# Latent attention: the wait for masked scores stands in front of the third output product, not the first

**Profile.** How to read it: one execution, slowest core, us unless ns; L and a number is a source line. 1 busy time by engine, 2 the same in 40 slices (tenths; PEclk the granted TensorE clock), 3 DMA queues, 4 the chain that set the end, 5 groups by cost and what they waited for, 6 DMA issues and landing times. The chain is left out here.

```text
span 2564.6 us, 40258 instructions
## 1 busy us (share of the span) xinstructions
PE 2220.3 (87%) x12222; PEld 1842.7 (72%) x12223; DVE 1460.1 (57%) x3143; ACT 1045.3 (41%) x2344; POOL 340.9 (13%) x462
## 2 busy tenths in 40 slices
PE   5788787489997769999999999997687999999996
PEld 4566665377775758888888888886475887887884
DVE  3654645676774647877777777776533224233345
ACT  3754737144443535444444443443423223233321
POOL 0100101343340310000000000000470000000024
PEclk9988899799998989999999999999798999999998
DMA  5341523300001011100001000001565114124136
GB/s 173 94 98 61 137 56 102 131 1 0 0 0 39 0 33 34 30 18 25 25 29 29 17 25 24 29 17 36 195 231 176 57 58 155 57 71 133 55 113 205
DMA packets 75031, 177.55 MB, mean 69 GB/s; under 512 B 9520, under 2 KB 25904, under 8 KB 71344
## 3 DMA queue, kind: packets, MB, share of 16 engines
q1 hardware_dynamic: 58816, 118.74, 15.1%
q0 software_dynamic: 16112, 57.68, 6.8%
HBM read 102.98 MB, written 49.28 MB: 59 GB/s over the span
## 5 line engine op out<-in xcount | busy, mean ns | idle before, releaser
L2350 PE MATMUL e_psum<-e_w_hi,e_xt_hi 128*128 (+1 forms) x560 | 227.8, 407 | 21.9 <-DVE e_xt_lo L2298 9.5
L2350 PE MATMUL e_psum<-e_w_hi,e_xt_lo 128*128 (+1 forms) x560 | 221.4, 395 | 0.0
L2350 PE MATMUL e_psum<-e_w_lo,e_xt_hi 128*128 (+1 forms) x560 | 220.6, 394 | 0.0
L2326 DVE TENSOR_TENSOR e_product<-e_gated,e_psum 128x512 f32<-128x512 f32 x70 | 48.1, 687 | 221.3 <-PE e_psum L2350 218.5
L366 DVE CUSTOM_DVE_ANT_0 a_masked<-a_psum,a_mask 128x256 f32<-128x256 f32 (+3 forms) x256 | 114.9, 486 | 103.4 <-PE a_psum L478 95.9
L1511 ACT ACTIVATE d_probs<-d_probs,d_low 128x128 f32<-128x128 f32 (+3 forms) x256 | 142.2, 556 | 76.9 <-DVE d_low L1599 76.9
L1628 DVE SCALAR_TENSOR_TENSOR x_res<-d_psum,d_rinv,x_res 128x512 f32<-128x512 f32 x256 | 172.7, 736 | 1.1 <-PE d_psum L1646 1.1
L490 PE MATMUL a_psum<-ident,a_probs 128*128 128x128 f32 x640 | 94.8, 303 | 65.3 <-DVE a_probs_t L381 40.4
L311 ACT ACTIVATE a_probs<-a_masked,a_low 128x256 f32<-128x256 f32 (+3 forms) x256 | 140.5, 561 | 8.9 <-DVE a_low L366 8.9
L2350 PEld LDWEIGHTS e_psum<-e_w_hi,e_xt_hi 128*128 128x128 f32 x560 | 106.7, 191 | 44.9 <-issue 14.0
L490 PEld LDWEIGHTS a_psum<-ident,a_probs 128*128 128x128 f32 x640 | 81.3, 156 | 77.9 <-ACT a_probs_t L287 49.2
(11 more groups left out here) (315 smaller groups left out, 6291.9 us busy)
## 6 DMA issues: line engine op xcount, KB each, us to landing
e_raw<-d_weights_dram POOLq DMA_DIRECT2D x27, 1024.0 KB, 7.1
e_xs<-slot_in SPq DMA_DIRECT2D x70, 256.0 KB, 2.7
slot_out<-e_ys SPq DMA_DIRECT2D x54, 256.0 KB, 2.0
slot_in<-zeros SPq DMA_DIRECT2D x4, 3328.0 KB, 15.9
head_raw<-c_heads_dram SPq DMA_DIRECT2D x16, 768.0 KB, 4.2
a_q_stack<-a_qk_hi SPq DMA_DIRECT2D x32, 256.0 KB, 3.7
a_xn<-b_weights_dram SPq DMA_DIRECT2D x8, 1024.0 KB, 7.8
b_raw<-b_weights_dram SPq DMA_DIRECT2D x8, 1024.0 KB, 4.9
```

The lines of the kernel that those rows point to most:

```text
L2326: dve.tensor_tensor(product[:], gated[:], psum[:, GATE_BANK, :], ALU.mult).then_inc(product_ready, 1)
L2350: ins = pe.matmul(out, a, c, start=first and i == 0, stop=last and i == 2)
```

**Timings so far.**

| what | value |
|---|---|
| median of three runs | 2572.63 us (2567.62 to 2581.85) |
| the profiled execution, its own time | 2566.62 us |
| its span | 2564.6 us |
| mean granted TensorE clock | 0.949 |
| TensorE matmul busy | 2220.3 us (87%) |
| VectorE busy | 1460.1 us (57%) |
| ScalarE busy | 1045.3 us (41%) |

**Reference program.**

```python
def _L1_attn_ref(hidden_states, Wq_a, q_norm_w, Wq_b, Wk_rope, Wkv_a, kv_norm_w, Wkv_b, Wo):
    ...
    scores = jnp.einsum('bqhd,bkhd->bhqk', qf, kf) * scale
    mask = jnp.tril(jnp.ones((T, T), dtype=bool))
    scores = jnp.where(mask[None, None], scores, jnp.finfo(scores.dtype).min)
    p = jax.nn.softmax(scores, axis=-1)
    o = jnp.einsum('bhqk,bkhd->bqhd', p, v)
    o = o.reshape(B, T, H * D_V) @ Wo
    return o
```

**Patch.** The wait for the four masked tiles of step s-1 is taken out of its place between the transposes and the output products. It stands inside the output products, in front of the third one, the first that writes a bank which held scores. In steps without output products it stays where it was. The first two products wait only for the low half of the mixed values.

```diff
@@ def outputs(o):
                 pe.wait_ge(o_lo_ready, o.count(1, 1))
                 slot = o.head.off % 2
                 for i, bank in enumerate(L_OUT_BANKS):
+                    if i == 2 and begun(o.back(-2)):
+
+                        pe.wait_ge(masked_ready, o.back(-2).count(TPB, TPB))
                     rows = slice(P * i, P * i + P)
                     three(psum[:, bank, :], o_hi[:, rows], o_lo[:, rows], wvo_hi[:, slot, :],
                           wvo_lo[:, slot, :], True, True).then_inc(out_ready, 1)
@@ def step(s):
                     if prepares(s, 3):
                         pe.wait_ge(wvo_lo_ready, nxt.count(1, 1))
                     turn(e)
-                if begun(n):
+                if begun(n) and not begun(o):
                     pe.wait_ge(masked_ready, n.count(TPB, TPB))
                 if begun(o):
                     if for_pair(s):
```

**After the run.** The edit saved 0.75% of the run time.

The changed kernel takes 2555.02 us, the median of six runs (2547.11 to 2560.56), against 2571.3 us (2567.62 to 2581.85, six runs) for the kernel before. The ratio is 0.9925, with a 95% interval of 0.9898 to 0.9952: 0.75% faster, or 19 us by the means of the runs (16 us between the medians), with 12 to 26 us inside the interval. The profiled executions differ by less, spans of 2564.6 us before and 2558.7 us after, since stages that the change does not touch took longer in the second one: step 3 starts 11 us later in it. So the attention stage is compared by itself. From the first transpose's weight load of step 3 to that of step 64, TensorE needs 787.41 us before and 766.23 us after: 21.2 us less.

What follows compares the result with a forecast made beforehand. The prediction took TensorE to bound the attention stage. Savings of 9.7 us (moved products), 3 us (clock) and 1 us (ordinary handover), with nothing added, summed to 13.7 us and a forecast of 2559 us, range 2548 to 2571.

Steps and rivals of the forecast that it cites:

- TensorE sets the pace: Latent attention, about 950 to 1785 us: TensorE is busy nearly throughout, so its gain carries to the end.
- Seven waits of 2.6 us: TensorE's waits for masked scores, 18.4 us in all: two output products fit into each, saving 9.7 us.
- A third of the clock's loss: Matmuls behind the seven waits: shorter idle avoids a third of the lower clock's cost, saving 3 us.
- 1 us for the ordinary handover: Ordinary steps: first output weight load starts 0.20 us behind the transposes; 1 us saved over the stage.
- The strongest way to the other side: Wait inside the outputs: third product's weights load only after it, 0.2 us in 64 steps, 12.8 us more, 2585 us.
- VectorE's own chain keeps part of the gain: Steps with the rotation: VectorE's chain may keep part of the gain, leaving about 2565 us.

Runs made afterwards that it cites:

- spare wait: The changed kernel with one more wait, always already met, in front of the first output product; 2562.11 us in its one run.

**Why the time fell, and where the prediction held and missed.**

The kernel became 0.75% faster (ratio 0.9925, 0.9898 to 0.9952), 2571.3 to 2555.02 us. In the attention stage, from step 3 to step 64, TensorE needs 766.23 us instead of 787.41, 21.2 us less. The main cause is in five steps, the first ones of the loop body after each jump back (the turns of the loop). VectorE stalls there, and TensorE waited 3.4 us each time for the masked scores. With the wait in front of the third product TensorE does two products in the meantime and waits 1.65 us, and its clock stays up behind the wait. That is 13.8 of the 21.2 us. With the new place in these steps alone, the stage got 14.95 us shorter and the kernel 0.44% faster (0.9939 to 0.9972); with it in all others alone, 7.84 us and 0.31% (0.9957 to 0.998).

The second part is the handover: the time from the first transpose's weight load to the first output product's, which every step has. In the kernel before it ended with the masked scores even in ordinary steps: 1.29 us in most, and 1.45 us in the 18 rotation steps (the second to fourth of each loop body, where TensorE also waits for the rotation of the queries). After the change it is 1.21 us in both.

The 21.2 us, by durations from the two traces:

- Two products inside the stall: six matmul starts 0.23 us apart, 1.4 us in each of five steps, 7.0 us.
- The clock: the twelve output matmuls' loads took 3.89 us in the mean before, and take 2.43 us in a step without a stall, 1.46 us in each of five steps, 7.3 us.
- The wait ends about 0.2 us sooner after the transposes' start, 1.0 us. The single steps scatter by as much (4.71 to 5.01 us before, 4.62 to 4.86 after), so this may be chance.
- The handover from the transposes to the outputs in the 56 other steps: 0.24 us in each of the 18 rotation steps, and 0.09 us in the mean of the 38 others, 7.7 us. Their other intervals take 0.3 us back.
- Given back: 0.3 us in each of the five, 1.5 us. TensorE reaches the projection for the next rotation sooner, and its weight load then waits 0.4 us for VectorE's first addition of an output product, which frees the bank (five waits, 2.0 us in all).

TensorE's seven waits for the masked scores in the kernel before, from its timeline (start, us, operation, idle before and what ended it):

```profile
956.33 0.50 PE L1646 MATMUL d_psum<-lat_hi,d_wp_hi 128*128 128x512 f32 x1 [0.90 <-DVE d_low L1599]
1036.74 0.49 PE L1646 MATMUL d_psum<-d_wvo_hi,d_o_hi 128*128 128x512 f32 x1 [0.28 <-DVE d_low L1599]
1141.34 0.51 PE L1646 MATMUL d_psum<-d_wvo_hi,d_o_hi 128*128 128x512 f32 x1 [3.53 <-DVE d_low L1599]
1247.51 0.79 PE L1646 MATMUL d_psum<-d_wvo_hi,d_o_hi 128*128 128x512 f32 x1 [3.46 <-DVE d_low L1599]
1353.37 0.79 PE L1646 MATMUL d_psum<-d_wvo_hi,d_o_hi 128*128 128x512 f32 x1 [3.24 <-DVE d_low L1599]
1459.43 0.79 PE L1646 MATMUL d_psum<-d_wvo_hi,d_o_hi 128*128 128x512 f32 x1 [3.44 <-DVE d_low L1599]
1565.47 0.79 PE L1646 MATMUL d_psum<-d_wvo_hi,d_o_hi 128*128 128x512 f32 x1 [3.51 <-DVE d_low L1599]
```

Point by point:

- **TensorE sets the pace, so the gain reaches the end.** Right. Each piece of the change shortens the stage by its own size: the pieces found in the turn steps alone (14.95) and in the others alone (7.84) add up to 22.8 us against 21.2 for both. Of the difference, 0.9 us is what the turn steps gained in the second of these kernels, where the clock stayed up in two of five though nothing was moved there.
- **Seven waits of 2.6 us, each with 1.4 us to gain, 9.7 us.** Mis-sized. Of the 18.4 us, 17.2 stand in five waits of 3.2 to 3.5 us, one at each turn of the loop. Of the other two, one of 0.90 us stands in front of a projection, where the change does nothing, and one of 0.28 us in front of the outputs of step 8. The term measured 7.0 us. A mean over waits of two kinds had hidden that only five are long. Behind each of the five stand two stalls of VectorE, not the one of 1.57 us that the prediction named: the first, 2.47 us in the same step, comes ahead of the low half of the mixed values.
- **A third of the clock's loss, 3 us.** Mis-sized. It came back in full in all five steps, 7.3 us. It is shown apart from the moved work: with the two products computed inside the stall and once more behind it, so that nothing is saved, the stage still got 5.5 us shorter, and in four of five steps the granted clock behind the stall was 1.00, where before it was 0.51, the lower of the two levels (1.2 and 2.4 GHz). It is a strong tendency and no rule: over all kernels with the loop, the clock stayed up in 19 of 20 turn steps with products inside the stall, and in two of 10 without.
- **1 us for the ordinary handover.** This was the largest miss: it is 7.7 us. The masking ended last in these steps too, by less than 0.1 us. A row that names no releaser ("issue", 0.20 us) was taken as a trifle of an ordinary step. It stands in all 18 rotation steps, of which that step is one, and the same wait cost 0.08 us in the others without any mark. With one always-met wait added, the handover stayed at 1.21 us, so it is not the price of an instruction. In the 18 rotation steps the loop adds 0.16 us: there a register instruction carries the wait, and it and a second control instruction go through only once the wait has ended, ahead of the weight load. The load starts 0.17 us behind the register instruction, and with the loop written out these steps fall back to the 0.08 us of the rest.
- **The strongest way to the other side: 0.2 us of break in front of the third product in each of 64 steps.** It did not come: outside the turn steps the outputs take 2.43 us before and after.
- **A weaker one: VectorE's own chain keeps part of the gain, leaving about 2565 us.** The mechanism is there, at 0.3 us for each turn, 1.5 us instead of some 6.

The prediction of 2559 us and its range held, but the nearness of the figure is in part luck. Its terms add up to 13.7 us, where the stage gained 21.2: the two that were too small (clock and handover, 11 us) outweigh the one that was too large and the part given back (4 us). The whole kernel gained less than the stage did in the traces, 16 us by the medians and 19 by the ratio.

The stalls themselves belong to the loop. With it written out, the five are gone and the kernel before takes 2539.22 us instead of 2574.79. The Trainium skill says, in "Runtime: NRT & Kernel Launch" under "Instruction fetch mechanics", that a taken branch whose target is not in the sequencer's current window waits for a fetch of that page. The trace agrees in this: VectorE's two stalls of 2.3 to 2.6 and about 1.6 us stand at the turn, name no releaser, and vanish with the branch; the first pass through the loop body, which no jump back precedes, has neither. No run here separates the fetch from another cost of jumping back. What the change gains in straight code is 4.2 us of the stage (758.62 to 754.41 us; the whole kernel went from 2539.22 to 2531.88 us). The rest of its gain is relief from what the loop costs: its stalls, and the register instructions in the rotation steps.

**What to carry to other kernels.**

Put a wait in front of the first instruction that really needs it, and look at the instructions ahead of that point as filler for stalls that are not planned: here two products of 1.4 us were worth 2.8 us each time, because they also kept the clock up. Before sizing a wait from its total, list its instances, as five long ones and two short ones are not seven middling ones. And when the bottleneck engine hands over from one group to the next in every step, compare that interval between kinds of steps, since 0.08 us that no row of waits marks were 3 us over 38 steps.

**What the runs showed that was not expected.**

- Idle stretches of TensorE of like length did not have like effects on the granted clock. In the kernel with the wait moved in the other steps only, the stretch of 3.26 us was followed by matmuls 0.43 us apart and the one of 3.40 us by matmuls 0.23 us apart. With the products computed twice, a stretch of 1.87 us was followed by 0.50 of the clock in one step; with the spare wait, one of 1.88 us was followed by matmuls 0.23 us apart. Where the lower clock came, it cost a step's outputs 1.3 to 2.0 us (3.71 to 4.44 us against 2.43), and its coming cannot be read from the length of the stretch.
- A wait that is already met cost TensorE nothing that the trace shows (handover 1.21 us with and without it), but an unmet one on a register instruction, with one more control instruction in front of the weight load, cost 0.16 us more than one that the load itself carries (1.45 against 1.29 us).
- Writing out the loop of 64 steps made the kernel 1.46% faster (ratio 0.9854), twice what the change did. The stage accounts for 28.8 us of it; the remaining 7 us, by the medians, lie outside the steps compared, and their cause is open.
